# Reordering the engine programs of the last stages, and one GpSimd call, in an eight-core transformer stack

## The edit

Two things. In GpSimd's step of the first attention the normalisation of batch b + 4 goes from behind the split of the queries to the head of the step. In the own stages the lists of all four engines and one pair of bank turns are put in another order; no call is added or dropped, and SyncE's list stays. Among the moves: VectorE's `f2.sum_weights` goes from between the first maxima of a1 to behind the last; GpSimd's `f1.make_router` and `f3.make_router` go behind the key parts of a2; `keys3.tensor_keys` goes from a1 into f1 and `f1.spread_base` the other way. The hunks left out swap neighbouring calls of f1, a2, a3 and f3 in the same manner.

```diff
@@ -897,13 +897,13 @@
 
             pool.wait_ge(weights_in, 16 * 3)
             for b in range(B):
+                if b + PREPARED < B:
+                    normalise(b + PREPARED)
                 split_max(b, 1)
                 if b + 1 < B:
                     take_v(b + 1, 1 - b % 2)
                 if b + 2 < B:
                     split_qk(b + 2)
-                if b + PREPARED < B:
-                    normalise(b + PREPARED)
                 if b + 1 < B:
                     split_max(b + 1, 0)
                 add_bias(b)
@@ -1734,7 +1734,7 @@
 
 
 
-    MAX_TURNS = (("a1", 0, 0, 8), ("a1", 1, 0, 8), ("a3 keys",), ("f2 sum",), ("f1 base",), ("a3 values",), ("a2", 0, 0, 8),
+    MAX_TURNS = (("a1", 0, 0, 8), ("a1", 1, 0, 8), ("f1 base",), ("a3 keys",), ("a3 values",), ("f2 sum",), ("a2", 0, 0, 8),
                  ("f3 base",), ("a2", 1, 0, 8), ("a3", 0, 0, 8), ("a3", 1, 0, 8))
 
     SCORE_TURNS = (("a2 keys",), ("a2 values",), ("a1", 0, 0, 8), ("a1", 1, 0, 8), ("f1", 0, 0, 8), ("f1", 1, 0, 8),
@@ -2615,43 +2615,42 @@
         keys2.tensor_keys(pe)
         a1.max_scores(pe, 0, 4)
         a1.max_scores(pe, 0, 5)
+        a1.turn_max(pe, 0, 0)
         own.wait_turn(pe, own.score_turns, "a2 values")
         keys2.tensor_values(pe)
-        a1.turn_max(pe, 0, 0)
         a1.max_scores(pe, 0, 6)
-        a1.max_scores(pe, 0, 7)
         a1.scores(pe, 0, 0)
         a1.scores(pe, 0, 1)
+        a1.max_scores(pe, 0, 7)
+        a1.scores(pe, 0, 2)
+        a1.scores(pe, 0, 3)
+        a1.weigh(pe, 0, 0)
         a1.max_scores(pe, 1, 0)
-        a1.scores(pe, 0, 2)
+        a1.weigh(pe, 0, 1)
+        a1.turn_max(pe, 0, 1)
         a1.max_scores(pe, 1, 1)
-        a1.scores(pe, 0, 3)
-        a1.turn_max(pe, 0, 1)
-        a1.weigh(pe, 0, 0)
         a1.max_scores(pe, 1, 2)
-        a1.weigh(pe, 0, 1)
         a1.scores(pe, 0, 4)
         a1.scores(pe, 0, 5)
         a1.turn_heads(pe, 0, 0)
         a1.max_scores(pe, 1, 3)
         a1.scores(pe, 0, 6)
         a1.scores(pe, 0, 7)
+        a1.max_scores(pe, 1, 4)
+        a1.max_scores(pe, 1, 5)
+        a1.turn_max(pe, 1, 0)
         a1.weigh(pe, 0, 2)
-        a1.max_scores(pe, 1, 4)
         a1.weigh(pe, 0, 3)
-        a1.max_scores(pe, 1, 5)
         a1.max_scores(pe, 1, 6)
+        a1.max_scores(pe, 1, 7)
         a1.turn_heads(pe, 0, 1)
-        a1.turn_max(pe, 1, 0)
-        a1.max_scores(pe, 1, 7)
-        own.wait_turn(pe, own.max_turns, "a3 keys")
-        keys3.tensor_keys(pe)
-        a1.turn_out(pe, 0)
         a1.scores(pe, 1, 0)
         a1.scores(pe, 1, 1)
+        f1.spread_base(pe)
+        a1.turn_out(pe, 0)
+        a1.scores(pe, 1, 2)
+        a1.turn_max(pe, 1, 1)
         a1.project_out(pe, 0)
-        a1.turn_max(pe, 1, 1)
-        a1.scores(pe, 1, 2)
         a1.scores(pe, 1, 3)
         a1.weigh(pe, 1, 0)
         a1.scores(pe, 1, 4)
@@ -2663,48 +2662,49 @@
         a1.weigh(pe, 1, 2)
         f1.turn(pe, 0)
         a1.weigh(pe, 1, 3)
-        f2.spread_sum(pe)
+        f1.score(pe, 0)
         f1.up(pe, 0, 0)
+        f1.up(pe, 0, 1)
         a1.turn_heads(pe, 1, 1)
-        f1.up(pe, 0, 1)
-        a1.turn_out(pe, 1)
-        f1.score(pe, 0)
-        f1.spread_base(pe)
+        own.wait_turn(pe, own.max_turns, "a3 keys")
+        keys3.tensor_keys(pe)
         own.wait_turn(pe, own.max_turns, "a3 values")
         keys3.tensor_values(pe)
-        a1.project_out(pe, 1)
+        a1.turn_out(pe, 1)
+        f2.spread_sum(pe)
         f1.up(pe, 0, 2)
         f1.up(pe, 0, 3)
+        a1.project_out(pe, 1)
+        f1.up(pe, 0, 4)
         f1.down(pe, 0, 0)
         f1.down(pe, 0, 1)
-        f1.up(pe, 0, 4)
         f1.up(pe, 0, 5)
+        f1.up(pe, 0, 6)
         f1.down(pe, 0, 2)
-        f1.up(pe, 0, 6)
+        f1.down(pe, 0, 3)
...
@@ -2763,15 +2763,15 @@
         a2.scores(pe, 1, 7)
         a2.weigh(pe, 1, 2)
         a2.weigh(pe, 1, 3)
+        a2.turn_heads(pe, 1, 1)
         f2.turn(pe, 0)
-        a2.turn_heads(pe, 1, 1)
+        a2.turn_out(pe, 1)
         f2.multiply(pe, 0)
-        a2.turn_out(pe, 1)
         a2.project_out(pe, 1)
-        a3.warm(pe, 0, 5)
+        a3.warm(pe, 0, 6)
         a3.turn(pe, 0)
         a3.query(pe, 0)
-        a3.warm(pe, 0, 5)
+        a3.warm(pe, 0, 4)
         a3.place(pe, 0, 0)
         a3.place(pe, 0, 1)
         a3.max_scores(pe, 0, 0)
...
@@ -2916,8 +2916,8 @@
         a1.stack(act, 1, 0)
         a1.stack(act, 1, 1)
         keys2.scalar_keys(act)
+        a1.take_max(act, 0, 0)
         keys2.scalar_values(act)
-        a1.take_max(act, 0, 0)
         a1.exponent(act, 0, 0)
         a1.exponent(act, 0, 1)
         a1.exponent(act, 0, 2)
@@ -2928,14 +2928,14 @@
         a1.exponent(act, 0, 5)
         a1.exponent(act, 0, 6)
         a1.exponent(act, 0, 7)
+        a1.take_max(act, 1, 0)
         a1.take_values(act, 0, 1)
-        a1.take_max(act, 1, 0)
-        keys3.scalar_keys(act)
-        a1.take_out(act, 0)
         a1.exponent(act, 1, 0)
         a1.exponent(act, 1, 1)
+        a1.take_out(act, 0)
+        f1.take_base(act)
+        a1.exponent(act, 1, 2)
         a1.take_max(act, 1, 1)
-        a1.exponent(act, 1, 2)
         a1.exponent(act, 1, 3)
         a1.exponent(act, 1, 4)
         a1.exponent(act, 1, 5)
@@ -2946,9 +2946,9 @@
         f1.copy_turned(act, 0)
         a1.take_values(act, 1, 1)
         f1.act_unit(act, 0, 0)
+        keys3.scalar_keys(act)
+        f1.act_unit(act, 0, 1)
         a1.take_out(act, 1)
-        f1.act_unit(act, 0, 1)
-        f1.take_base(act)
         keys3.scalar_values(act)
         f1.act_unit(act, 0, 2)
         f1.act_unit(act, 0, 3)
...
@@ -3086,7 +3086,6 @@
         a1.split(chain, dve, 1)
         a1.head_max(dve, 0, 0)
         a1.head_max(dve, 0, 1)
-        f2.sum_weights(dve)
         a1.head_max(dve, 0, 2)
         a1.head_max(dve, 0, 3)
         a1.split_max(chain, dve, 0, 0)
@@ -3104,58 +3103,59 @@
         a1.head_max(dve, 1, 4)
         a1.head_max(dve, 1, 5)
         a1.head_max(dve, 1, 6)
+        a1.head_max(dve, 1, 7)
         a1.take_heads(chain, dve, 0, 1)
-        a1.head_max(dve, 1, 7)
         a1.split_max(chain, dve, 1, 1)
+        f2.sum_weights(dve)
         a1.add_out(chain, dve, 0)
         f1.take_moments(chain, dve, 0)
         f1.normalise(chain, dve, 0)
         f1.rescale(dve, 0)
         a1.take_heads(chain, dve, 1, 0)
         f1.norms(chain, dve, 0)
-        f2.take_mean(chain, dve)
+        f1.choose_nearest(chain, dve, 0)
         a1.take_heads(chain, dve, 1, 1)
         f1.gate_unit(dve, 0, 0)
         f1.gate_unit(dve, 0, 1)
+        f2.take_mean(chain, dve)
+        f1.gate_unit(dve, 0, 2)
         a1.add_out(chain, dve, 1)
-        f1.choose_nearest(chain, dve, 0)
-        f1.gate_unit(dve, 0, 2)
         f1.take_moments(chain, dve, 1)
         f1.gate_unit(dve, 0, 3)
+        f1.gate_unit(dve, 0, 4)
         f1.add(dve, 0, 0)
         f1.add(dve, 0, 1)
         f1.normalise(chain, dve, 1)
-        f1.gate_unit(dve, 0, 4)
         f1.gate_unit(dve, 0, 5)
+        f1.gate_unit(dve, 0, 6)
+        f1.add(dve, 0, 2)
         f1.rescale(dve, 1)
-        f1.add(dve, 0, 2)
+        f1.add(dve, 0, 3)
         f1.norms(chain, dve, 1)
-        f1.gate_unit(dve, 0, 6)
         f1.gate_unit(dve, 0, 7)
-        f1.add(dve, 0, 3)
         f1.add(dve, 0, 4)
+        f1.add(dve, 0, 5)
         f1.choose_nearest(chain, dve, 1)
         f1.gate_unit(dve, 1, 0)
         f1.gate_unit(dve, 1, 1)
-        f1.add(dve, 0, 5)
         f1.add(dve, 0, 6)
-        f1.gate_unit(dve, 1, 2)
         f1.add(dve, 0, 7)
         f1.add(dve, 1, 0)
         f1.finish(dve, 0)
         a2.take_moments(chain, dve, 0)
+        f1.gate_unit(dve, 1, 2)
+        a2.normalise(dve, 0)
...
@@ -3283,23 +3283,23 @@
         a1.add_bias(pool, 0)
         a1.add_bias(pool, 1)
         keys2.gpsimd_masks(pool)
+        keys2.gpsimd_rotate(pool)
+        keys2.gpsimd_part(pool, 0)
+        keys2.gpsimd_values(pool)
+        keys2.gpsimd_part(pool, 1)
+        keys2.gpsimd_part(pool, 2)
         f1.make_router(pool)
         keys3.gpsimd_masks(pool)
-        keys2.gpsimd_rotate(pool)
-        keys2.gpsimd_part(pool, 0)
+        f1.root(chain, pool, 0)
+        f1.root_square(chain, pool, 0)
         f3.make_router(pool)
-        keys2.gpsimd_part(pool, 1)
-        keys2.gpsimd_values(pool)
-        keys2.gpsimd_part(pool, 2)
         keys3.gpsimd_part(pool, 0)
+        f2.round_weights(chain, pool)
+        f1.root(chain, pool, 1)
+        keys3.gpsimd_values(pool)
         keys3.gpsimd_part(pool, 1)
-        f1.root(chain, pool, 0)
+        f1.root_square(chain, pool, 1)
         keys3.gpsimd_part(pool, 2)
-        f1.root_square(chain, pool, 0)
-        f2.round_weights(chain, pool)
-        keys3.gpsimd_values(pool)
-        f1.root(chain, pool, 1)
-        f1.root_square(chain, pool, 1)
         a2.root(chain, pool, 0)
         a2.add_bias(pool, 0)
         a2.root(chain, pool, 1)
```

(173 more changed lines are left out.)

## The computation

```python
x = x + attention0(norm(x), ctx)   # 16 heads of 8, softmax(q k / sqrt(8)) v
x = x + experts0(norm(x))          # 32 experts with a capacity over all tokens, top 4, and a shared one
x = x + attention1(norm(x), ctx)   # biases, full mask                    "a1"
x = x + experts1(norm(x))          # 8 experts, nearest centroid          "f1"
x = x + attention2(norm(x), ctx)   # rotary, causal                       "a2"
x = x + ternary(norm(x))           # weight rounded to -1, 0, 1 by mean(abs(weight))  "f2"
x = x + attention3(norm(x), ctx)   # key mask                             "a3"
x = x + experts3(norm(x))          # 16 experts, top 4, hidden 512        "f3"
```

## Where the time went without the edit

| what | value |
| --- | --- |
| time, median of 3 runs | 404.21 us (403.35 to 408.9) |
| the profiled execution: its own time / span of its slowest core (2) | 409.0 / 407.3 us |
| spans of the eight cores | 392.8 to 407.3 us |
| core 2, busy share: TensorE, ScalarE, VectorE, GpSimd | 89%, 63%, 61%, 38% |
| core 2, TensorE busy in 220 to 230, 230 to 240, 240 to 250 us | 7.61, 6.37, 10.00 of 10 us |
| core 2, granted TensorE clock in 230 to 240, 240 to 250 us | 0.88, 0.78 of full |
| core 2, TensorE busy in five slices of 10 us, 290 to 340 us | 8.90, 9.36, 8.24, 8.34, 9.39 us |
| core 2, TensorE busy in 350 to 390 us | 40.0 of 40 us |
| longest wait of TensorE for a maxima bank (h_nmax, L1939): core 2 / 4 / 0 / cores 3, 5, 7 | 3.6 / 2.4 / 1.6 us / none |
| wait of VectorE for f_beta (L2475): core 2 / 4 / 0 / 7 / 3 and 5 | 4.2 / 3.0 / 2.2 / 0.2 us / none |

### Its profile

How to read it: one execution, slowest core, us unless ns; L and a number is a source line. 1 busy time by engine, 2 the same in 40 slices (tenths; PEclk the granted TensorE clock), 3 DMA queues, 4 the chain that set the end, 5 groups by cost and what they waited for, 6 DMA issues and landing times. The chain is left out here.

```text
span 407.3 us, 9200 instructions; the slowest of 8 cores (392.8 to 407.3 us)
## 1 busy us (share of the span) xinstructions
PE 363.1 (89%) x3259; PEld 269.2 (66%) x3259; DVE 247.4 (61%) x787; ACT 255.9 (63%) x601; POOL 153.0 (38%) x325
## 2 busy tenths in 40 slices
PE   4498999999998898799999869999998899999996
PEld 1375566666655554368788535699764467999996
DVE  5976777777778572419756456476865965421213
ACT  5167887887877677478775416732465277679552
POOL 7454483563652032627997470531113101000000
PEclk9689999999999899999999969999999989999999
DMA  6423556355454800290110389420500000000000
GB/s 178 113 78 105 132 155 185 108 147 154 158 147 119 276 2 1 40 333 30 41 38 2 77 230 389 137 78 0 204 6 2 1 2 2 2 2 2 7 2 6
DMA packets 39781, 37.60 MB, mean 92 GB/s; under 512 B 3717, under 2 KB 36664, under 8 KB 38712
## 3 DMA queue, kind: packets, MB, share of 16 engines
q1 hardware_dynamic: 39736, 37.01, 30.9%
HBM read 29.78 MB, written 7.21 MB: 91 GB/s over the span
## 5 line engine op out<-in xcount | busy, mean ns | idle before, releaser
L724 DVE TENSOR_REDUCE a_nmax<-bank 128x2 f32<-128x512 f32 x128 | 82.5, 686 | 30.1 <-PE bank L434 29.7
L657 ACT ACTIVATE a_probs<-bank 128x512 f32<-128x512 f32 x128 | 70.2, 607 | 14.6 <-PE bank L457 13.9
L434 PE MATMUL bank<-ks,qs 96*128 96x256 bf16 x256 | 50.0, 276 | 4.4 <-DMA ks<-a_k_dram 3.6
L457 PE MATMUL bank<-qs,ks 128*128 128x256 bf16 x256 | 49.4, 277 | 2.0 <-ACT qs L625 2.0
L2360 PE MATMUL bank<-xnT,expert_weights 128*128 128x128 f32 x384 | 47.7, 276 | 0.5 <-issue 0.5
L2360 PEld LDWEIGHTS bank<-xnT,expert_weights 128*128 128x128 f32 x384 | 45.0, 192 | 1.1 <-issue 1.0
L475 PE MATMUL bank<-a_probs,vaug 128*32 128x256 f32 x512 | 34.5, 387 | 2.5 <-ACT a_probs L657 2.5
L1954 DVE TENSOR_REDUCE h_nmax<-bank 128x2 f32<-128x512 f32 (+1 forms) x48 | 29.3, 639 | 12.0 <-PE bank L1940 8.7
L457 PEld LDWEIGHTS bank<-qs,ks 128*128 128x128 bf16 x256 | 21.1, 98 | 18.0 <-ACT a_probs L657 7.6
L1332 PE MATMUL bank<-xnT,expert_weights 128*128 128x256 f32 x132 | 31.0, 384 | 1.4 <-PEq L89 1.0
L434 PEld LDWEIGHTS bank<-ks,qs 96*128 96x128 bf16 x256 | 22.7, 99 | 13.4 <-DMA ks<-a_k_dram 4.4
(11 more groups left out here) (341 smaller groups left out, 734.3 us busy)
## 6 DMA issues: line engine op xcount, KB each, us to landing
expert_weights<-in_f_weights SPq DMA_DIRECT2D x8, 1024.0 KB, 11.0
expert_weights<-in_f_weights SPq DMA_DIRECT2D x8, 792.0 KB, 6.8
ks<-a_k_dram SPq DMA_DIRECT2D x32, 96.0 KB, 4.0
expert_weights<-in_f_weights SPq DMA_DIRECT2D x4, 768.0 KB, 8.8
qs<-a_q_dram SPq DMA_DIRECT2D x14, 192.0 KB, 3.0
a_k_dram<-a_parts SPq DMA_DIRECT2D x8, 192.0 KB, 2.1
a_q_dram<-a_parts SPq DMA_DIRECT2D x7, 192.0 KB, 2.2
ks<-a_k_dram SPq DMA_DIRECT2D x6, 192.0 KB, 3.2
```

Source lines behind the costliest of these rows:

```text
L434: i = pe.matmul(bank[:, t * S:(t + 1) * S], q[:, t * P:(t + 1) * P], k, start=True, stop=True)
L457: i = pe.matmul(bank[:, t * S:(t + 1) * S], k[:, t * P:(t + 1) * P], q, start=True, stop=True)
L657: act.activation(probs[:, h % (2 * QUARTER), :], c.psum[SCB[(H * b + h) % len(SCB)]][:, :], ACT.Exp, scale=SCALE).then_inc(exp_done, 1)
L724: dve.tensor_reduce(nmax[:, h // 8, :, h % 8], c.psum[MAXB[h % 2]][:, :].rearrange("p (t k) -> p t k", t=2), AXX, ALU.max, negate=True).th ...
```

## A guess before measuring

TensorE, busy 89% of the span, was taken to bound the kernel. 407.3 - 5.5 - 1.5 - 0.5 = 399.8 us on the profiled core; 5.2 us off the 404.2 us median gave 399.0 us, range 394.0 to 404.0.

## On the chip

Faster: a run takes 1.2% less time than it did.

| | before | after |
| --- | --- | --- |
| median time | 405.53 us (20 runs; the three of above among them) | 400.39 us (20 runs) |
| ratio after / before | | 0.988, 95% interval 0.985 to 0.991 |
| profiled execution, its own time / span of its slowest core | 409.0 / 407.3 us | 404.58 / 402.9 us |
| TensorE busy on that core | 363.1 us | 360.0 us |
| mean over the cores, defined below | 398.9 and 398.1 us | 394.9 us (18 runs) |

A forecast was written before the change was run, and what follows sets the result against it.

The forecast's parts named there:

- The wait and the clock behind it: Own stages, core 2: TensorE idles 3.63 us behind VectorE's f_beta wait, then loses 1.9 us at lower clock; about 5.5 us.
- The slowest core counts, and what is won on it counts only down to the next: Whole time: core 2 ends at 407.3 us, core 7 at 400.3; gains beyond that need core 7 faster too.
- The normalisation at the head of GpSimd's step gives every core 1.5 us: First attention: TensorE's four waits for xn from GpSimd, 2.3 us in all, go; some given back, 1.5 us won.
- The swaps of neighbouring calls: 0.5 us: a2, a3, f3: swaps meet only small gaps (2 to 3 us in 290 to 340 us); 0 to 1 us.
- The strongest way to the other side: Own stages: TensorE meets a load or GpSimd result in a new place, stands still, drops its clock; about 413 us.

## Looking back

### Why the prediction was right, and where its sum was not

The prediction said 399.0 us; 400.39 us was measured, 1.2% below before. **The main cause is the one it named first: VectorE's sum of a later stage's weights stood between the first maxima of a1 and waited there for a load.** Moved alone, that one call shortened the own stages from 174.7 to 172.2 us (mean of the eight cores of one profile), and put back alone into the changed kernel it lengthened them from 171.3 to 173.7 us. That is 2.5 and 2.4 us of the 3.4 us that the own stages lost. In whole times its share is smaller and less sure: the mean of the eight cores' spans, over runs in which no core's granted clock was below 0.93, fell by 1.9 us with the call moved alone and by about 4 us with the whole change (398.9 and 398.1 us before, 394.9 and 394.2 us after), and it was 2.3 us higher than after with the call put back. By the time of the slowest core the call moved alone has ratio 0.9971, whose interval (0.993 to 1.002) holds 1, and the whole change without it 0.9947 (0.990 to 1.000).

Step by step:

- **The wait and the clock behind it.** The prediction took 3.6 us for the standstill and 1.9 us for the matmuls at the lower clock on core 2, 5.5 us together. Right, and a little short: from a1's first query parts to a2's, core 2 took 57.2 us before, and 51.0 us is what the stretch takes at full clock when only that call is moved, so 6.2 us. In the traces the granted clock falls to 0.50, its 1.2 GHz level, behind standstills of 3.6 and 5.1 us. Shorter ones went either way: with the normalisation alone, it fell on a core whose longest was 0.9 us and stayed at 1.00 on one with 1.3 us; on three cores of the kernel before it stayed at 1.00 behind longest ones of 1.0 to 1.6 us; and with the call put back it fell on core 2 behind one of 1.9 us and a second of 0.8 us. The Trainium skill states in "TensorE: Matmul & The Clock Gate", section "What's actually happening", that the gate knows two levels only, 1.2 and 2.4 GHz; the 0.50 that the kernel with the normalisation alone shows for 238 to 244 us agrees, and values between 0.50 and 1.00 are read as stretches that hold both.
- **The slowest core counts, and what is won on it counts only down to the next.** Right: the worst stretches, 57.2 and 57.1 us, went to 52.0, while stretches of 52.6 us went to 50.4 or 52.0 only.
- **The normalisation at the head of GpSimd's step gives every core 1.5 us.** This step failed. Its mechanism is there: TensorE's waits for xn are gone on every core, and the first attention is 1.1 us shorter (124.3 to 123.2 us, means of 32 cores each, from four profiles without and four with the new place). In the time of the slowest core nothing of it is seen. With the normalisation moved alone the kernel took 408.39 us against 406.86, ratio 1.0055 (1.0012 to 1.0099), so slower; and with the own stages alone, without it, 401.28 and 400.48 us, as good as the whole change's 400.39. The prediction put the same gain on the core that sets the time as on the others. In five of the eight profiles the slowest core is the one on which TensorE waits longest for key loads in the first attention (4.1 to 7.1 us; 7.1 us on core 3 of the changed kernel), and the longest attention of a profile was no shorter with the new place (mean 127.6 us, 125.4 to 130.7) than without (127.0 us, 125.9 to 127.5). That the key loads eat the gain is a reading of these profiles; no run tested it.
- **The swaps of neighbouring calls: 0.5 us.** Too small by half, though inside the 0 to 1 us that were given: with the one call already moved, all the others bring the own stages from 172.2 to 171.3 us, and without it, from 174.7 to 173.7. Of that 0.6 us is in a1 and f1 (51.0 to 50.4 us at full clock) and 0.5 us behind a3's second query (80.5 to 80.0 us), while a2's first half takes 0.3 us longer (8.8 to 9.1 us from its first query parts to its second). The gaps it had to work with were misread: TensorE is busy 44.2 of the 50 us from 290 to 340 us, so they hold 5.8 us and not 2 to 3.
- **The strongest way to the other side**, that a moved call meets a late load in a new place, did not come: the sum at its new place waits for nothing, and the early spread of f1's base neither.

The closeness of the number is thus partly luck: 5.2 us were taken off and 5.1 measured, but the term of 1.5 us was not seen in the slowest core's time, and the own stages brought more than reckoned.

Three things stay open. Where the rest of the gain comes from: the swaps are worth 0.9 to 1.0 us in the traces of the own stages, while the times leave about 2 us of the mean of the spans to everything but the one call, with standard errors near 0.5 us. Whether the key waits of the worst core are longer with the quicker steps (4.2 to 7.1 us with the new place, 3.2 to 4.8 without): the ranges overlap, and a pair of kernels run for it had equal means, 2.1 and 2.2 us. And why the normalisation alone makes the kernel slower: in its one profile TensorE stands still behind the sum on all eight cores (0.6 to 5.1 us, mean 2.3 us), against five cores and a mean of 1.4 us before, but nothing shows what made the loads later.

### What to carry to other kernels

In a fixed engine program, a call that belongs to a later stage and waits for a load blocks everything behind it; put it where its load has long landed, even if its engine looks idle where it stands. Here it also waited for more than it reads: the sum uses f_w only, but its semaphore counts f_gamma and f_beta too. On core 2 of the kernel before f_w landed at about 235.7 us, 2.1 us before the sum started; no run tried a wait for f_w alone. And on several cores, price a saving on the core that sets the time: here a wait that all cores lost was worth nothing that the slowest core's time shows.

### What the runs showed of the hardware

- A short wait and the clock trade places. Before, the cores whose own stages began with the clock drop (0.72 in the first 6 us, worth 1.6 us: 52.6 against 51.0 us from a1's first query parts to a2's) waited 0 to 0.2 us for f_beta; those that began at full clock waited 1.6 to 4.2 us.
- That drop follows a pause that looks the same on all cores: TensorE waits 1.5 or 1.6 us at the block's head (L128), and then some cores show 0.72 and others 1.00 for the same work. Three of eight cores had the drop before, one with the normalisation moved alone, three and five in two profiles of the same kernel (the own stages alone), and five after. Such a term is not to be forecast core by core. A second one, worth 1.6 us too (82.1 against 80.5 us from a3's second query to the end), came on three cores before and on one after. Between before and after the two changes cancel in the mean of the cores: two cores more with the first, two fewer with the second.
- A key load that is late costs twice. On the changed kernel's core 3, TensorE waits 3.61 us and the next matmuls run at the low level; later the same ones take 0.39 us (timeline):

```profile
38.99 0.61 PE L434 MATMUL bank<-ks,qs 96*128 96x256 bf16 x2 [3.61 <-DMA ks<-a_k_dram]
...
103.49 0.39 PE L434 MATMUL bank<-ks,qs 96*128 96x256 bf16 x2 [0.21 <-DMA ks<-a_k_dram]
```

Its windows show the clock in the two stretches with long key waits (3.6 and 3.3 us) against one without (us, TensorE busy, granted clock, DMA share, GB/s):

```profile
32.00:50.00 18.00, 14.26 (x112) 0.81 0.44 110
...
66.00:82.00 16.00, 15.61 (x157) 1.00 0.59 156
...
130.00:146.00 16.00, 12.48 (x113) 0.89 0.72 203
```

That core's attention is 130.7 us long and core 1's 121.1 us; 5.6 us of the 9.6 are key waits (7.1 against 1.5). TensorE's busy time for the same matmuls is 118.3 against 113.9 us, and the granted clock is at 0.50 around both long key waits on core 3 and nowhere in core 1's attention.
